# Causal mask of the diagonal score block: added by VectorE in PSUM instead of by a TensorE matmul

## The chip, the core and the metric

The kernel runs on one core of one Trainium2 chip. The core has five instruction streams that run side by side and wait for each other through semaphores: PE (TensorE, matmuls, with its weight loads shown apart as PEld), DVE (VectorE), ACT (ScalarE), POOL (GpSimd) and SP (which here issues the DMA transfers). Matmul results land in PSUM, everything else stands in SBUF. The metric is the device time of one execution in microseconds.

## What is computed

Two layers, each an attention-like part and a channel-mixing part with a layer normalisation behind each. The change touches the first part of the first layer alone:

```
def _L0_attn_ref(x, W):                      # x: 8 sequences x 1024 tokens x 128
    kv = x @ W.T
    K, V = (kv[..., :d], kv[..., d:])
    causal = jnp.tril(jnp.ones((n, n), dtype=bool))
    mask = jnp.where(causal, jnp.float32(0.0), -jnp.inf).astype(x.dtype)
    scores = jnp.einsum('bqd,bkd->bqk', x, K) + mask
    attn = jax.nn.softmax(scores, axis=-1)
    return x + jnp.einsum('bqk,bkd->bqd', attn, V)
...
x = _layernorm(x + _L0_attn_ref(x, L0_attn_W), axis=-1)
x = _layernorm(x + _L0_ffn_ref(x, ...), axis=-1)       # channel mixing
x = _layernorm(x + _L1_attn_ref(x, ...), axis=-1)      # a state-space scan
x = _layernorm(x + _L1_ffn_ref(x, ...), axis=-1)       # three blocks of two linears
```

## The kernel before

There are three phases in a row: attention with channel mixing (up to about 310 us), the scan (to about 960 us), the last channel part. Only the first contains the change.

The first phase loops over the batch, `iteration(i, ...)`, for i = 0 to 8. In iteration i the attention of sequence i runs together with the channel mixing of sequence i-1 (`channel`) and with the last normalisation of sequence i-2 (`older`). So iteration 0 has attention alone, iteration 1 attention and channel mixing, iterations 2 to 7 all three (these six are the steady ones), iteration 8 no attention. Each engine has its order written out by hand; nothing is reordered at run time, and an engine whose next instruction waits holds all that stands behind it.

Inside an iteration PE first transposes x (L552), makes the keys (L560, into the PSUM tensor `score[0]`) and the values (L564, into `score[1]`). Then come ten steps s = 0 to 9. With q a block of 128 query rows, step s holds on PE the scores of q = s, then `weigh_values` of q = s-2, then `transpose_probs` of q = s-1, and between them pieces of channel mixing (`EARLY` and `LATE`, L59 and L60). The scores of q go into `score[q % 2]`: L577 makes the part left of the diagonal, L579 the diagonal block of 128x128, and L580 adds the mask to that block with a third matmul, of a bf16 identity (`ident16`) and a bf16 mask (0 on and under the diagonal, -1e30 above it), which accumulates in PSUM and then raises `scored`.

The chain of one q is: PE scores (L577, L579, L580) -> DVE row maximum `find_max` (L751) -> ACT exponential with row sum (L720, two instructions) -> PE transposes of the probabilities (L591) -> copies of them to SBUF, even groups by ACT (L729), odd ones by DVE (L771) -> PE product with the values (L599) -> DVE `combine` (L759) and statistics (L776). The two score tensors are in turn, so the scores of q also wait for the exponential of q-2.

Beside this chain DVE does the statistics and normalisation of the older sequence (L801, L807, L814), the inputs of channel mixing `xk` and `xr` (L782), and gates (L788, L794). ACT does channel mixing's copies, ReLU (L691) and gate (L696). The second ReLU-input matmul (L619, `channel_piece` n = 3, at step 6) may not overwrite `mix` before the first ReLU (L691) has read it.

Ahead of the loop DVE casts the mask and the identity to bf16 (L913, L914), and PE waits for both (`consts`, L668) before its first transpose.

Of the kernel before, what the change touches and what calls it, by code (L numbers as in the profile page):

```python
# [6 lines left out]
BF16 = mybir.dt.bfloat16  # L7
I32 = mybir.dt.int32
ALU = mybir.AluOpType
# [3 lines left out]
P = 128  # L13
BATCH = 8
T = 1024
CH = T // P
# [19 lines left out]
def chunk(c):  # L36
    return slice(c * P, (c + 1) * P)
# [306 lines left out]
def attention_phase(nc, d, keep):  # L344
# [6 lines left out]
    with ExitStack() as ctx:  # L351
        def sb(name, shape, dt=F32):
            return ctx.enter_context(nc.sbuf_tensor(name + "_sb", shape, dt))

        def ps(name, cols):
            return ctx.enter_context(nc.psum_tensor(name, [P, cols], F32))

        def sem(name):
            return ctx.enter_context(nc.semaphore(name))

        ident, x_all, pr = keep["ident"], keep["x_all"], keep["projections"]
        a_log, a_pos, pick32 = sb("a_log", [P, N]), sb("a_pos", [P, N]), sb("pick32", [K3, 2 * N])
        rows32, f_rows32 = sb("rows32", [96, 2, P]), sb("f_rows32", [96, LINEARS, P])
        q, scale = sb("q", [P, LINEARS, P], I32), sb("scale", [P, LINEARS, P])
        lora_a, lora_b = sb("lora_a", [RANK, LINEARS, P]), sb("lora_b", [RANK, LINEARS, P])
        w_key, w_val = sb("w_key", [P, P]), sb("w_val", [P, P])
        w_r, w_k, w_v = sb("w_r", [P, P]), sb("w_k", [P, P]), sb("w_v", [P, P])
        mu = sb("mu", [P, 2])
        w_mean, row_mean = sb("w_mean", [P, BLOCKS]), sb("row_mean", [96, BLOCKS])
        mask32, mask, ident16 = sb("mask32", [P, P]), sb("mask", [P, P], BF16), sb("ident16", [P, P], BF16)  # L370
        minus_half = sb("a_minus_half", [P, CH])
        xin, xx = sb("xin", [P, CH, P]), sb("xx", [P, CH, P])
        xT, kT, val = sb("xT", [P, T]), sb("kT", [P, T]), sb("val", [P, CH, P])
# [11 lines left out]
        score = [ps("score0", T), ps("score1", T)]  # L385
# [6 lines left out]
        minus_made = sem("minus_made")  # L392
        act_settled = sem("a_act_settled")
        zero_made = sem("zero_made")
        consts = sem("consts")
        x_in = sem("x_in")
        xx_made = sem("xx_made")
        xT_ready = sem("xT_ready")
# [5 lines left out]
        scored = sem("scored")  # L404
# [41 lines left out]
        block = ctx.enter_context(nc.Block())  # L446

        x_dram = d["L0_attn_x"].rearrange("b (c p) d -> p b c d", p=P)
        weights = [(ident[:], d["ident"]), (w_key[:], d["w_key"]), (w_val[:], d["w_val"]), (mask32[:], d["mask"]),
                   (w_r[:], d["w_r"]), (w_k[:], d["w_k"]), (w_v[:], d["w_v"]), (mu[:], d["mu"])]  # L450
        later = [(keep[name][:], d[name]) for name in
                 ("w_dt", "w_x", "w_z", "w_out", "w_bc", "b_bc", "b_dt", "b_x", "gamma", "beta", "f_cols")] + [
# [92 lines left out]
        def _(pe):  # L545
# [22 lines left out]
            def scores(i, q):  # L568
                if q < 2:

                    pe.wait_ge(v_copied if q else k_copied, 2 * i + 2)
                else:
                    pe.wait_ge(exp_done, CH * i + q - 1)
                s = score[q % 2]
                for lo in range(0, q * P, HALF):
                    hi = min(lo + HALF, q * P)
                    pe.matmul(s[:, lo:hi], xT[:, chunk(q)], kT[:, lo:hi], start=True, stop=True)  # L577

                pe.matmul(s[:, chunk(q)], xT[:, chunk(q)], kT[:, chunk(q)], start=True, stop=False)  # L579
                pe.matmul(s[:, chunk(q)], ident16[:], mask[:], start=False, stop=True).then_inc(scored, 1)  # L580

            def transpose_probs(i, q):
                pe.wait_ge(exp_done, CH * i + q + 1)
# [10 lines left out]
            def weigh_values(i, q):  # L594
                for g, _, _ in groups(q):
                    pe.wait_ge(odd_copied if g % 2 else even_copied, GROUPS // 2 * i + g // 2 + 1)
                wait(pe, combined, CH * i + q)
                for k in range(q + 1):
                    mm = pe.matmul(pv[:, 0:P], probsT[:, q % 2, chunk(k)], val[:, k, :], start=k == 0, stop=k == q)  # L599
                mm.then_inc(pv_done, 1)  # L600
# [38 lines left out]
            def iteration(i, attend, channel):  # L639
                if attend:  # L640
                    transpose_x(i)
                    keys_values(i)
                for s in range(CH + 2):
                    if attend and s < CH:
                        scores(i, s)
                    if channel:
                        for n in EARLY.get(s, ()):
                            channel_piece(i - 1, n)
                    if attend and s >= 2:
                        weigh_values(i, s - 2)  # L650
                    if attend and 1 <= s <= CH:
                        transpose_probs(i, s - 1)
                    if channel:
                        for n in LATE.get(s, ()):
                            channel_piece(i - 1, n)
                    if not attend:
                        for n in PIECES.get(s, ()):
                            if n == 4:
                                pe.wait_ge(later_in, 16 * len(later))
                                pe.wait_ge(x2_ready, CH)  # L660
                                pe.wait_ge(exp_done, CH * BATCH)
                            if n == 9:
                                pe.wait_ge(picks, 4)
                                pe.wait_ge(rows_made, 5)
                            pr.on_tensor(pe, score[1], x_all[:, 0], 0, n)

            pe.wait_ge(weights_in, 16 * len(weights))
            pe.wait_ge(consts, 2)  # L668
            iteration(0, True, False)
            iteration(1, True, True)  # L670
            with pe.Fori(2, BATCH) as i:
# [76 lines left out]
        def _(dve):  # L748
            def find_max(i, q):
                dve.wait_ge(scored, CH * i + q + 1)  # L750
                dve.tensor_reduce(negmax[:, q % 2:q % 2 + 1], score[q % 2][:, 0:(q + 1) * P], AX.X, ALU.max,  # L751
                                  negate=True).then_inc(max_found, 1)

# [116 lines left out]
            def iteration(i, attend, channel, older):  # L870
# [6 lines left out]
                for s in range(CH + 2):  # L877
                    if attend:
                        if s < CH:
                            find_max(i, s)  # L880
                        if 1 <= s <= CH:
                            invert(i, s - 1)
                        if s >= 2:
                            combine(i, s - 2)
                        if 1 <= s <= CH:
                            copy_odd(i, s - 1)
                        if s >= 2:
                            sum_up(i, s - 2)

                    if older and s < 3:  # L890
                        sum_up2(b - 1, THIRDS[s])
                    if older and s == 3:
                        aggregate(b - 1, stats2, summed2, mv2, mv2_ready)
                    if older and 5 <= s < 8:
                        normalise_x2(b - 1, THIRDS[s - 5])
                    if channel and s in (4, 5):
                        mix_inputs(b, s == 5)
                    if channel and s == 8:
                        apply_gate(b, 0)
                        add_x1(b, 0)  # L900
                    if not attend and s in (0, 7):
                        later_weights(s == 7)
                    if not attend:
                        for n in DVE_PIECES.get(s, ()):
                            pr.on_vector(dve, score[1], 0, n)
# [4 lines left out]
                    add_x1(b, 1)  # L910

            dve.wait_ge(weights_in, 16 * len(weights))
            dve.tensor_copy(mask[:], mask32[:]).then_inc(consts, 1)  # L913
            dve.tensor_copy(ident16[:], ident[:]).then_inc(consts, 1)  # L914
            iteration(0, True, False, False)
            iteration(1, True, True, False)
            with dve.Fori(2, BATCH) as i:
# [588 lines left out]
def build(nc, d):  # L1506
    with ExitStack() as ctx:
        keep = keep_on_chip(nc, ctx)
        attention_phase(nc, d, keep)
        keep["output"] = Output(nc, ctx, keep)  # L1510
        ssm_phase(nc, d, keep)
        ffn_phase(nc, d, keep)
# [44 lines left out]
```

## Time and profile before

| | |
|---|---|
| median of 3 runs | 1125.57 us (1124.78 to 1127.31) |
| profiled execution | 1127.75 us, of which the span of instructions is 1125.7 us |
| PE busy | 843.3 us (75%), 4844 matmuls |
| DVE busy | 954.0 us (85%), 1400 instructions |
| ACT busy | 588.7 us (52%), 794 |
| POOL busy | 688.8 us (61%), 474 |
| mean granted TensorE clock | 0.886 of full speed; 1.00 in the stretches of the attention loop |
| key matmul L560 first issued, iterations 3 to 7 | 108.03, 142.16, 176.29, 210.4, 244.5 us |

A busy share over the whole span mixes the three phases. For this change the stretch that counts is one steady iteration of the first phase, from one key matmul to the next. A row of the timeline has start, duration, engine, line, operation, output<-inputs and shapes, a count where neighbours are merged, and in brackets the idle time of the engine before it and who ended that.

### The profile page before, as it was taken

To read this page: it belongs to the slowest core of one execution; us is meant where nothing else is said; L and a number is where in the kernel's file an instruction comes from. 1 tells how busy PE (TensorE), PEld (TensorE's weight loads), DVE (VectorE), ACT (ScalarE), POOL (GpSimd) and SP (SyncE) were. 2 spreads that over 40 slices of the span, in tenths; PEclk is the share of its full clock that TensorE was granted. 3 is DMA by queue.
4 is the path that set the end of the run, shared out by engine and by line. 5 is a ranking of instruction groups with operands and counts; after the bars stand their busy time and mean duration, and the time that the engine had idled before them with its cause. 6 is when DMAs were issued, how large, how long until landed. Compare 5 with 4: busy or idle time off the path is not lost. (4 is left out here: it accounts for less than half of the span.)

```text
span 1125.7 us, 15167 instructions
## 1 busy us (share of the span) xinstructions
PE 843.3 (75%) x4844; PEld 609.5 (54%) x4844; DVE 954.0 (85%) x1400; ACT 588.7 (52%) x794; POOL 688.8 (61%) x474
## 2 busy tenths in 40 slices
PE   7899999999647667766767575676576665899995
PEld 5777877778314344443444353443453444687674
DVE  3566777767579999999999999999999999677774
ACT  3444444344456555556457456546555542456666
POOL 0334344333459876767778599568667774467656
PEclk9999999999868878889789789788888776999998
DMA  3000000000000000000000000000000000000001
GB/s 102 20 20 1 19 19 19 19 0 0 1 19 1 0 20 20 1 0 20 1 0 19 0 19 0 0 19 0 0 0 0 0 1 1 1 10 29 29 29 56
DMA packets 21171, 14.35 MB, mean 13 GB/s; under 512 B 2118, under 2 KB 19913, under 8 KB 21132
## 3 DMA queue, kind: packets, MB, share of 16 engines
q1 hardware_dynamic: 21132, 13.86, 3.9%
q8 instruction: 21, 0.34, 0.1%
q14 instruction: 18, 0.15, 0.0%
HBM read 5.99 MB, written 4.19 MB: 9 GB/s over the span
## 5 line engine op out<-in xcount | busy, mean ns | idle before, releaser
L1007 POOL TENSOR_TENSOR xb_sb<-u_sb,bn_sb 128x1024 f32<-128x1024 f32 x128 | 443.2, 3484 | 147.9 <-ACT bn_sb L1098 100.9
L1139 DVE TENSOR_TENSOR_SCAN h_sb<-a_sb,xb_sb 128x1024 f32<-128x1024 f32 x128 | 372.5, 2911 | 5.3 <-POOL xb_sb L1007 5.3
L1098 ACT ACTIVATE bn_sb<-b_bank 128x1024 f32<-128x1024 f32 x128 | 131.0, 1024 | 242.5 <-PE b_bank L1044 240.4
L1050 PE MATMUL c_bank<-bc_sb,pick_sb 96*128 (+1 forms) x256 | 96.8, 468 | 191.9 <-DVE hc_sb L1147 191.6
L1060 PEld LDWEIGHTS y<-ident_sb,hc_sb 128*128 128x128 f32 x1024 | 155.2, 172 | 37.8 <-issue 22.3
L1060 PE MATMUL y<-ident_sb,hc_sb 128*128 128x128 f32 x1024 | 171.7, 324 | 0.9 <-DVE yz_sb L314 0.9
L1050 PEld LDWEIGHTS c_bank<-bc_sb,pick_sb 96*128 96x128 bf16 x256 | 18.9, 105 | 254.5 <-DVE hc_sb L1147 247.3
L1147 DVE TENSOR_TENSOR hc_sb<-h_sb,c_bank 128x1024 f32<-128x1024 f32 x128 | 152.5, 1191 | 3.6 <-PE c_bank L1050 3.4
L1107 ACT ACTIVATE a_sb<-dt_sb,a_neg_sb 128x1024 f32 (+1 forms) x128 | 145.8, 1140 | 0.0
L1044 PE MATMUL b_bank<-bc_sb,pick_sb 96*128 (+1 forms) x256 | 94.7, 458 | 6.6 <-ACT bn_sb L1098 4.8
L720 ACT ACTIVATE probs_sb<-score,negmax_sb 128x128 f32<-128x128 f32 (+3 forms) x64 | 47.4, 740 | 78.4 <-DVE negmax_sb L751 78.3
L599 PE MATMUL pv<-val_sb,probsT_sb 128*128 128x128 f32 x576 | 78.5, 281 | 5.4 <-ACT probsT_sb L729 4.2
L502 POOL TENSOR_SCALAR var_eps_sb<-mv_sb 128x8 f32<-128x8 f32 x15 | 4.1, 275 | 127.4 <-DVE mv_sb L807 126.8
L599 PEld LDWEIGHTS pv<-val_sb,probsT_sb 128*128 128x128 f32 x576 | 69.8, 191 | 13.8 <-ACT probsT_sb L729 8.8
L751 DVE TENSOR_REDUCE negmax_sb<-score 128x1 f32<-128x128 f32 (+3 forms) x64 | 48.2, 753 | 22.7 <-PE score L580 21.8
L577 PE MATMUL score<-kT_sb,xT_sb 128*128 128x512 f32 (+3 forms) x160 | 58.3, 470 | 4.0 <-DVE val_sb L875 4.0
L331 DVE TENSOR_SCALAR x_all_sb<-res_sb,s_mv_sb,s_rstd_sb 128x128 f32 (+1 forms) x64 | 59.8, 994 | 0.0
L1044 PEld LDWEIGHTS b_bank<-bc_sb,pick_sb 96*128 96x128 bf16 x256 | 28.4, 114 | 50.0 <-issue 21.7
L1292 POOL TENSOR_TENSOR f_rstd_sb<-f_var_eps_sb,f_minus_half_sb 128x4 f32<-128x4 f32 x48 | 48.5, 1011 | 4.0
L759 DVE SCALAR_TENSOR_TENSOR att_sb<-pv,rinv_sb,xx_sb 128x128 f32<-128x128 f32 x64 | 22.2, 346 | 27.3 <-PE pv L599 25.1
L591 PE MATMUL turn<-ident_sb,probs_sb 128*128 128x128 f32 x288 | 42.3, 274 | 0.6
L1459 DVE TENSOR_REDUCE f_ss_sb<-sq_sb 128x4 f32<-128x512 f32 x48 | 32.6, 679 | 7.9 <-ACT sq_sb L1406 7.5
(206 smaller groups left out, 1640.7 us busy)
## 6 DMA issues: line engine op xcount, KB each, us to landing
xin_sb<-L_attn_x SPq DMA_DIRECT2D x8, 512.0 KB, 3.3
out<-out_sb SPq DMA_DIRECT2D x16, 256.0 KB, 2.2
x_sb<-x_all_sb SPq DMA_DIRECT2D x7, 512.0 KB, 2.9
q_sb<-q SPq DMA_DIRECT2D x1, 384.0 KB
scale_sb<-scale SPq DMA_DIRECT2D x1, 384.0 KB
lora_a_sb<-lora_a SPq DMA_DIRECT2D x1, 96.0 KB
lora_b_sb<-lora_b SPq DMA_DIRECT2D x1, 96.0 KB
ident_sb<-ident SPq DMA_DIRECT2D x1, 64.0 KB, 3.1
```

Source lines behind the costliest of these rows:

```text
L331: dve.tensor_scalar(rows[:, c, :], self.res[:, c, :], self.mv[:, c, 0:1], self.rstd[:, c:c + 1], ALU.subtract, ALU.mult).then_inc(self.x3_ ...
L577: pe.matmul(s[:, lo:hi], xT[:, chunk(q)], kT[:, lo:hi], start=True, stop=True)
L599: mm = pe.matmul(pv[:, 0:P], probsT[:, q % 2, chunk(k)], val[:, k, :], start=k == 0, stop=k == q)
L1007: pool.tensor_tensor(xb[:, n % DEEP, :], slot(u, b), bn[:, n % DEEP, :], ALU.mult).then_inc(xb_ready, 1)
L1044: mm = pe.matmul(b_bank[:, half(f)], pick[:, k, :], slot(bc, b)[:, half(f)], start=True, stop=True)
L1050: mm = pe.matmul(c_bank[:, half(f)], pick[:, N + n, :], slot(bc, i)[:, half(f)], start=True, stop=True)
L1060: mm = pe.matmul(y[:, chunk(c)], hc[:, k % 2, chunk(c)], ident[:], is_transpose=True, start=k == 0 and c % HC == 0, stop=k == N - 1, skip_ ...
L1098: act.activation(bn[:, n % DEEP, :], b_bank[:], ACT.Copy).then_inc(b_copied, 1)
L1107: act.activation(a[:, n % DEEP, :], slot(dt, b), ACT.Exp, scale=a_neg[:, k:k + 1]).then_inc(a_ready, 1)
L1139: dve.tensor_tensor_scan(h[:, n % 4, :], a[:, n % DEEP, :], xb[:, n % DEEP, :], 0.0, ALU.mult, ALU.add).then_inc(scanned, 1)
L1147: dve.tensor_tensor(hc[:, n % 2, :], h[:, n % 4, :], c_bank[:], ALU.mult).then_inc(hc_ready, 1)
L1292: pool.tensor_tensor(rstd[n][:], var_eps[n][:], minus_half[:], ALU.pow).then_inc(rstd_ready, 1)
```

## The change

The matmul L580 goes, and L579 closes its own accumulation and raises `scored`. On DVE `find_max` gets a `tensor_tensor` add ahead of the maximum: diagonal block in PSUM plus the f32 mask in SBUF, written back in place to PSUM. The maximum then waits on DVE's own semaphore `masked`. The two casts ahead of the loop go, and PE's wait for them.

```
@@ PE, scores @@
-                pe.matmul(s[:, chunk(q)], xT[:, chunk(q)], kT[:, chunk(q)], start=True, stop=False)
-                pe.matmul(s[:, chunk(q)], ident16[:], mask[:], start=False, stop=True).then_inc(scored, 1)
+                pe.matmul(s[:, chunk(q)], xT[:, chunk(q)], kT[:, chunk(q)], start=True, stop=True).then_inc(scored, 1)
@@ PE, ahead of the loop @@
             pe.wait_ge(weights_in, 16 * len(weights))
-            pe.wait_ge(consts, 2)
@@ DVE, find_max @@
                 dve.wait_ge(scored, CH * i + q + 1)
+                dve.tensor_tensor(score[q % 2][:, chunk(q)], score[q % 2][:, chunk(q)], mask[:], ALU.add).then_inc(masked, 1)
+                dve.wait_ge(masked, CH * i + q + 1)
                 dve.tensor_reduce(negmax[:, q % 2:q % 2 + 1], score[q % 2][:, 0:(q + 1) * P], AX.X, ALU.max,
                                   negate=True).then_inc(max_found, 1)
@@ DVE, ahead of the loop @@
             dve.wait_ge(weights_in, 16 * len(weights))
-            dve.tensor_copy(mask[:], mask32[:]).then_inc(consts, 1)
-            dve.tensor_copy(ident16[:], ident[:]).then_inc(consts, 1)
```

On DVE, in a steady iteration at steps 0 to 2, the instructions stood so before (`negmax` is the row maximum, `stats` with `mixed` the older sequence's statistics, REGISTER_ALU and ISA prepare a semaphore's value or an address):

```order
L875 COPY val_sb<-score 128x512
L750 ISA
L751 TENSOR_REDUCE negmax_sb<-score 128x1
L799 ISA
L801 BN_STATS stats_sb<-mixed_sb 128x6 x3
L750 REGISTER_ALU
L751 TENSOR_REDUCE negmax_sb<-score 128x1
L764 RECIPROCAL rinv_sb<-rowsum_sb 128x1
L801 BN_STATS stats_sb<-mixed_sb 128x6 x3
L750 REGISTER_ALU
L751 TENSOR_REDUCE negmax_sb<-score 128x1
```

and stand so now:

```order
L875 COPY val_sb<-score 128x512
L748 ISA
L749 TENSOR_TENSOR score<-score,mask_sb 128x128
L751 TENSOR_REDUCE negmax_sb<-score 128x1
L799 ISA
L801 BN_STATS stats_sb<-mixed_sb 128x6 x3
L748 REGISTER_ALU
L749 TENSOR_TENSOR score<-score,mask_sb 128x128
L751 TENSOR_REDUCE negmax_sb<-score 128x1
L764 RECIPROCAL rinv_sb<-rowsum_sb 128x1
L801 BN_STATS stats_sb<-mixed_sb 128x6 x3
```

Each maximum has an addition right ahead of it, and nothing stands between the two that could fill the time of the new wait.

On PE, in a steady iteration at steps 0 to 2 (scores of q = 0, 1 and 2, transposes L591 and product with the values L599 of q = 0), before:

```order
L579 MATMUL score<-kT_sb,xT_sb 128x128
L580 MATMUL score<-mask_sb,ident_sb 128x128
L577 MATMUL score<-kT_sb,xT_sb 128x128
L579 MATMUL score<-kT_sb,xT_sb 128x128
L580 MATMUL score<-mask_sb,ident_sb 128x128
L583 REGISTER_ALU
L591 MATMUL turn<-ident_sb,probs_sb 128x128
L577 MATMUL score<-kT_sb,xT_sb 128x256
L579 MATMUL score<-kT_sb,xT_sb 128x128
L580 MATMUL score<-mask_sb,ident_sb 128x128
L596 REGISTER_ALU
L599 MATMUL pv<-val_sb,probsT_sb 128x128
```

and now:

```order
L579 MATMUL score<-kT_sb,xT_sb 128x128
L577 MATMUL score<-kT_sb,xT_sb 128x128
L579 MATMUL score<-kT_sb,xT_sb 128x128
L582 REGISTER_ALU
L590 MATMUL turn<-ident_sb,probs_sb 128x128
L577 MATMUL score<-kT_sb,xT_sb 128x256
L579 MATMUL score<-kT_sb,xT_sb 128x128
L595 REGISTER_ALU
L598 MATMUL pv<-val_sb,probsT_sb 128x128
```

PE loses one instruction of each q and nothing else moves. From there on line numbers in the changed file are one or two lower (L591 is L590, L599 is L598).

## Rows read from the trace of the kernel before

**Rows 1.** Windows: one steady iteration; stretch, its length, busy us (instructions) of PE, PEld, DVE, ACT, POOL, clock
```profile
142.16:176.29 34.13, 32.76 (x224) 26.71 (x225) 24.78 (x78) 14.84 (x33) 13.95 (x19) 1.00 0.05 15
```

**Rows 2.** Waits of PE, 12 to 276 us: total us, times, longest
```profile
PE pv L599 <- ACT probsT_sb L729: 4.2, 10, 0.9
```

**Rows 3.** Timeline of a steady iteration, steps 0 to 2
```profile
146.57 0.28 DVE L751 TENSOR_REDUCE negmax_sb<-score 128x1 f32<-128x128 f32 x1
146.77 0.67 DVE L801 BATCH_NORM_STATS2 stats_sb<-mixed_sb 128x6 f32<-128x128 f32 x3
...
147.33 0.19 ACT L720 ACTIVATION_READ_ACCUMULATOR probs_sb<-score,negmax_sb 128x1 f32 x1
147.51 0.42 DVE L751 TENSOR_REDUCE negmax_sb<-score 128x1 f32<-128x256 f32 x1
147.57 0.14 PEld L591 LDWEIGHTS turn<-ident_sb,probs_sb 128*128 128x128 f32 x1 [0.32 <-ACT probs_sb L720]
...
148.59 0.27 ACT L729 ACTIVATE probsT_sb<-turn 128x128 f32<-128x128 f32 x1
...
148.91 0.30 PEld L599 LDWEIGHTS pv<-val_sb,probsT_sb 128*128 128x128 f32 x2 [0.53 <-ACT probsT_sb L729]
...
149.60 0.35 DVE L759 SCALAR_TENSOR_TENSOR att_sb<-pv,rinv_sb,xx_sb 128x128 f32<-128x128 f32 x1 [0.33 <-PE pv L599]
```

**Rows 4.** Timelines of DVE, ACT and PE, same iteration, steps 4 to 6
```profile
153.51 0.83 DVE L751 TENSOR_REDUCE negmax_sb<-score 128x1 f32<-128x640 f32 x1 [0.77 <-PE score L580]
...
156.66 0.95 DVE L751 TENSOR_REDUCE negmax_sb<-score 128x1 f32<-128x768 f32 x1
...
159.16 0.60 ACT L691 ACTIVATE relu_sb<-mix 128x512 f32<-128x512 f32 x1
...
159.91 1.10 PE L619 MATMUL mix<-xk_sb,w_k_sb 128*128 128x512 f32 x2
```

**Rows 5.** Timelines of PE, DVE, ACT and PEld, same iteration, steps 7 and 8
```profile
165.23 0.22 PE L580 MATMUL score<-mask_sb,ident_sb 128*128 128x128 bf16 x1
165.29 1.56 PE L599 MATMUL pv<-val_sb,probsT_sb 128*128 128x128 f32 x12
...
165.49 1.23 DVE L751 TENSOR_REDUCE negmax_sb<-score 128x1 f32<-128x1024 f32 x1 [1.29 <-PE score L580]
...
168.00 0.59 ACT L729 ACTIVATE probsT_sb<-turn 128x512 f32<-128x512 f32 x1
...
168.64 1.53 PEld L599 LDWEIGHTS pv<-val_sb,probsT_sb 128*128 128x128 f32 x13 [0.33 <-ACT probsT_sb L729]
```

**Rows 6.** DVE operations near the added one: two page groups, two timeline rows
```profile
L1147 DVE TENSOR_TENSOR hc_sb<-h_sb,c_bank 128x1024 f32<-128x1024 f32 x128 | 152.5, 1191 | 3.6 <-PE c_bank L1050 3.4
...
L759 DVE SCALAR_TENSOR_TENSOR att_sb<-pv,rinv_sb,xx_sb 128x128 f32<-128x128 f32 x64 | 22.2, 346 | 27.3 <-PE pv L599 25.1
...
282.10 0.42 DVE L821 TENSOR_TENSOR rows_sb<-rows_sb 96x256 f32<-96x256 f32 x1
...
305.27 0.94 DVE L858 TENSOR_TENSOR w_sb<-score,w_sb 128x768 f32<-128x768 f32 x1
```

**Rows 7.** Timeline of DVE: an instruction that waits for the one before it
```profile
174.24 0.35 DVE L759 SCALAR_TENSOR_TENSOR att_sb<-pv,rinv_sb,xx_sb 128x128 f32<-128x128 f32 x1 [0.47 <-PE pv L599]
174.62 0.29 DVE L776 BATCH_NORM_STATS2 stats_sb<-att_sb 128x6 f32<-128x128 f32 x1
175.07 0.64 DVE L807 BATCH_NORM_AGGREGATE mv_sb<-stats_sb 128x2 f32<-128x6 f32 x8 [0.16 <-DVE stats_sb L776]
```

**Rows 8.** Timeline, start of the program
```profile
6.58 0.23 DVE L913 CAST mask_sb<-mask_sb 128x128 bf16<-128x128 f32 x1 [6.58 <-DMA mu_sb<-mu]
...
7.05 1.94 PE L552 MATMUL turn<-ident_sb,xin_sb 128*128 128x128 f32 x8 [7.05 <-DVE ident_sb L914]
```

**Rows 9.** Timeline of PE, iterations 0 and 1
```profile
17.00 0.49 PE L599 MATMUL pv<-val_sb,probsT_sb 128*128 128x128 f32 x2 [0.32 <-ACT probsT_sb L729]
...
33.05 1.83 PE L599 MATMUL pv<-val_sb,probsT_sb 128*128 128x128 f32 x14 [0.88 <-ACT probsT_sb L729]
...
48.77 0.71 PE L599 MATMUL pv<-val_sb,probsT_sb 128*128 128x128 f32 x4 [0.37 <-DVE probsT_sb L771]
```

More of the change, by code:

```diff
@@ L369, in attention_phase @@
         w_mean, row_mean = sb("w_mean", [P, BLOCKS]), sb("row_mean", [96, BLOCKS])
-        mask32, mask, ident16 = sb("mask32", [P, P]), sb("mask", [P, P], BF16), sb("ident16", [P, P], BF16)
+        mask = sb("mask", [P, P])
         minus_half = sb("a_minus_half", [P, CH])
@@ L394, in attention_phase @@
         zero_made = sem("zero_made")
-        consts = sem("consts")
+        masked = sem("masked")
         x_in = sem("x_in")
@@ L448, in attention_phase @@
         x_dram = d["L0_attn_x"].rearrange("b (c p) d -> p b c d", p=P)
-        weights = [(ident[:], d["ident"]), (w_key[:], d["w_key"]), (w_val[:], d["w_val"]), (mask32[:], d["mask"]),
+        weights = [(ident[:], d["ident"]), (w_key[:], d["w_key"]), (w_val[:], d["w_val"]), (mask[:], d["mask"]),
                    (w_r[:], d["w_r"]), (w_k[:], d["w_k"]), (w_v[:], d["w_v"]), (mu[:], d["mu"])]
@@ L577, in scores @@
                     pe.matmul(s[:, lo:hi], xT[:, chunk(q)], kT[:, lo:hi], start=True, stop=True)
-                pe.matmul(s[:, chunk(q)], xT[:, chunk(q)], kT[:, chunk(q)], start=True, stop=False)
-                pe.matmul(s[:, chunk(q)], ident16[:], mask[:], start=False, stop=True).then_inc(scored, 1)
+                pe.matmul(s[:, chunk(q)], xT[:, chunk(q)], kT[:, chunk(q)], start=True, stop=True).then_inc(scored, 1)
             def transpose_probs(i, q):
@@ L667, in _ @@
             pe.wait_ge(weights_in, 16 * len(weights))
-            pe.wait_ge(consts, 2)
             iteration(0, True, False)
@@ L750, in find_max @@
                 dve.wait_ge(scored, CH * i + q + 1)
+                dve.tensor_tensor(score[q % 2][:, chunk(q)], score[q % 2][:, chunk(q)], mask[:], ALU.add).then_inc(masked, 1)
+                dve.wait_ge(masked, CH * i + q + 1)
                 dve.tensor_reduce(negmax[:, q % 2:q % 2 + 1], score[q % 2][:, 0:(q + 1) * P], AX.X, ALU.max,
@@ L912, in _ @@
             dve.wait_ge(weights_in, 16 * len(weights))
-            dve.tensor_copy(mask[:], mask32[:]).then_inc(consts, 1)
-            dve.tensor_copy(ident16[:], ident[:]).then_inc(consts, 1)
             iteration(0, True, False, False)
```

## The prediction

> **What bounds the kernel now.** The page says DVE 85% and PE 75%, which would speak for taking work from PE only if DVE had room; but that is a mean over three phases. The change lies in the first phase, so I read the windows of one steady iteration first, then who waits for whom on PE, then the timeline of that iteration, engine by engine. The windows [rows 1] are to be read so: of 34.13 us PE is busy 32.76, DVE 24.78, ACT 14.84. PE is the bound there, DVE has 9.35 us idle in each iteration. By the windows alone the change is a gain: a PE instruction goes, and DVE has time to spare.
>
> The waits of PE [rows 2] say where this is not the whole story. PE's idle time in front of the product with the values (L599) is ended by ACT's copy of the transposed probabilities, ten times, 4.2 us in all. That copy hangs on ACT's exponential, and the exponential on the row maximum of DVE. The timeline shows three places in a steady iteration where DVE's maximum is on PE's path:
>
> 1. Steps 0 to 2 [rows 3]. The exponential of q = 0 ends at 147.33 + 0.19 = 147.52, and the transpose L591 starts at 147.57: PE waited for it. The copy of q = 0 by ACT stands behind the exponential of q = 1, ends at 148.86, and L599 starts at 148.91.
> 2. Step 6 [rows 4]. The first ReLU (L691) stands on ACT behind the exponential of q = 5; it ends at 159.76, and the matmul L619 that overwrites its source starts at 159.91. DVE's maximum of q = 5 starts at 156.66, directly behind its earlier work.
> 3. Step 8 [rows 5]. The maximum of q = 7 starts at 165.49, 0.04 us after the scores end (165.23 + 0.22); ACT's copy of q = 6 stands behind that exponential, ends at 168.59, and L599 starts at 168.64.
>
> Between these places PE runs without a gap that matters. So an iteration is PE work plus three crossings through DVE and ACT, and the change lengthens each crossing while it shortens the PE work.
>
> **What goes.** L580 stands on PE from 165.23 to the start of L599 at 165.29 [rows 5]: 0.06 us of PE's time, though its own duration is 0.22 (matmuls are pipelined). I call this p = 0.06. The scores are also ready 0.06 us earlier. Bounds: 0.06 to 0.10, if the weight load counts in its place; 64 of them are 3.8 us at p.
>
> At the start PE waits for the two casts: DVE has the weights at 6.58, PE starts at 7.05 [rows 8]. Without the casts PE starts about 0.05 after 6.58: 0.4 us gained, once.
>
> **What comes.** 64 additions on DVE, 128x128 f32, PSUM and SBUF to PSUM. The trace has no such form. Two additions of another length give a slope: (0.94 - 0.42) / (768 - 256) = 1.02 ns a column [rows 6]. Taken down to 128 columns, L821 gives 0.42 - 0.13 = 0.29 us, L858 (one input in PSUM) 0.94 - 0.65 = 0.29, and the product L1147 (also PSUM) 1.191 - 0.914 = 0.28. None writes PSUM, so that price is unknown. I take 0.28. Below: the same 0.28, since no row gives a reason for less. Above: 0.35, which is L759, the dearest 128-column form with a PSUM input.
>
> The maximum now waits for the addition. Where a DVE instruction waits for the one before it, it starts 0.03 after its end (174.24 + 0.35 = 174.59, next at 174.62); one such pair took 0.16 (L807) [rows 7]. Where it doesn't wait, it starts 0.08 before that end (146.57 + 0.28 = 146.85, next at 146.77 [rows 3]). So the start of each maximum moves by c = 0.28 + 0.03 = 0.31 us; bounds 0.28 - 0.08 = 0.20 and 0.35 + 0.16 = 0.51. I take 0.31, since the pair L759 and L776 is of the same kind.
>
> The Trainium skill (VectorE: DVE Perf Modes, the section on the TRN2 errata) gives an f32 `tensor_tensor` as (N + 151) / 0.96 ns, which is 0.29 us for 128 columns, and 120 + N cycles for PSUM to SBUF, 0.26 us. The rows scaled above lie at 0.28 to 0.29; by the page's two figures c would be 0.32 or 0.29, and the steady iteration below would come to +1.27 or +1.12 in place of +1.22.
>
> **The path through a steady iteration**, all as shifts against the rows.
>
> - Place 1. The maximum of q = 0 starts right behind DVE's copy of the values, so nothing absorbs the addition: exponential and L591 shift by c = 0.31. On DVE the statistics behind it end at 146.77 + 0.67 = 147.44; with the usual overlap DVE could have started at 147.36 and started at 147.51 [rows 3], 0.15 of slack. The maximum of q = 1 shifts by 2c - 0.15 = 0.47, and with it the exponential, the copy and L599.
> - Step 2. `combine` waits for PE there (0.33 idle) [rows 3], and the additions of q = 1 and 2 use that up: DVE goes on at +0.47, not +0.78. The addition of q = 3 makes it 0.78 on DVE. But before the maximum of q = 4 DVE idled 0.77 for the scores [rows 4], so from there PE's shift counts again: 0.47, less 2p for q = 3 and 4, is 0.35.
> - Place 2. From 0.35 two additions follow in a closed DVE chain (maximum of q = 4, copy, `xk`, maximum of q = 5): 0.35 + 2c = 0.97. Exponential, copy, ReLU and the second L619 shift by 0.97. PE alone would be at 0.29, so it stands still 0.68 us more.
> - Place 3. One more p: 0.91. DVE idled 1.29 before the maximum of q = 7 [rows 5], enough for its own 0.97 + c. The addition of q = 7 is open: 0.91 + c = 1.22 for the exponential, the copy and L599.
> - Behind it (products of q = 6 and 7, the second half of the channel mixing, x of the next sequence) PE is the bound, and DVE's work waits for it. The shift stays.
>
> So a steady iteration grows by 5c - 3p - 0.15 (0.15 is the slack of place 1): 0.47 - 0.12 + 0.62 - 0.06 + 0.31 = 1.22 us. Six of them: 7.3 us.
>
> Iterations 0 and 1 have less on DVE. In iteration 0 PE waits for ACT before L599 at 17.00 and, by 0.88, at 33.05 [rows 9]. It has no channel mixing and no older sequence, so DVE has no backlog and the crossings add one c each, not two: about 0.25 at the first, one more c near the product of q = 2, less the p's of q = 5 to 7, one more c at 33.05. I take +0.6. In iteration 1 the product at 48.77 waits for DVE behind POOL [rows 9], which eats the first crossing; then as above with fewer additions in a row: +0.6.
>
> Sum: 7.3 + 0.6 + 0.6 - 0.4 = +8.1 us. The phases behind begin when this one ends, and all engines reach that point equally late, so I pass it on whole. The profiled execution took 1127.75 us with a span of 1125.7; it would become 1135.9 with 1133.8. The median of the runs lies 2.2 lower, at 1125.57, and becomes 1133.7.
>
> **Rivals.**
>
> - *Hidden addition, PE wins.* The additions go into DVE's 9.35 us of idle time, and PE's work of 3.8 us and the start's 0.4 are saved: 1125.57 - 4.2 = 1121.4 us. For it: windows. Against it: the three places, where the idle time lies elsewhere. It decides where c falls under about 0.07 (5c less than 0.33), and the lowest bound is 0.20. 5%.
> - *They cancel.* Some crossing is covered by what I don't see (place 2 needs every link of its chain to be late), and each iteration is even: 1125.6 us. 7%.
> - *A free wait.* The maximum starts behind the addition as behind any other neighbour, 0.08 before its end: c = 0.20, a steady iteration +0.67, six 4.0, the first two with 0.7 less the start's 0.4: +4.3, 1129.9 us. For it: rows without a wait. Against it: [rows 7]. 15%. The Trainium skill (VectorE: DVE Perf Modes, the section on the DRAIN you can't avoid) says that a semaphore between chained DVE instructions costs nothing extra; by that rule it is this case, and the pair in rows 7 speaks against it by about 0.1 us.
> - *A dear write.* Writing PSUM or waiting for that write costs more, c = 0.51: a steady iteration +2.2, six 13.3, the rest about 1.6: +14.9, 1140.5 us. No row shows a DVE write to PSUM. 8%.
>
> **Numbers.** The forecast has 65%, with its own range from 1131.5 to 1136. The range that should hold 8 in 10 goes from the free wait with a dearer PE slot (4.3 less some 0.8) to just over the dear write: 1129 to 1140.8. A change of 0.2% (2.25 us) is about what a measurement of this kernel can tell. Slower by more: 65 + 15 + 8 = 88%; within: 7%; faster: 5%.
>
> **What the profile of the changed kernel would show.** Key matmuls 35.3 us apart in steady iterations (34.13 now). The addition at 0.28 us and the maximum 0.03 behind its end. Maximum, ReLU and L599 as the enders of PE's idle time, with PE's wait at step 6 near 0.7 us where there is hardly one now. DVE 64 x 0.28 = 18 us busier, PE busier nowhere. From the end of the loop on, the same times shifted by 8 us. I am wrong if the addition takes over 0.35 or its wait over 0.1, or if L619 at step 6 does not shift with the maximum of q = 5.

## The result and the profile after

The changed kernel is slower: 1136.09 us median (1131.03 to 1142.37, 18 runs) against 1129.05 us (1124.78 to 1134.08, 18 runs) of the kernel before. The ratio is 1.0071, 95% interval 1.0052 to 1.0090. On 1125.57 us, the median the prediction started from, that is +8.0 us, by the interval +5.9 to +10.1; +8.1 was forecast. The two medians lie 7.0 apart. The profiled span went from 1125.7 to 1134.1 us, +8.4.

Where in the span the time came is told by key matmuls and by the matmul behind the loop (the first of the lora product, L676 before, L674 after):

| us | before | after | difference |
|---|---|---|---|
| first transpose on PE | 7.05 | 6.55 | -0.50 |
| first value matmul | 12.22 | 11.04 | -1.18 |
| from there to the key matmul of iteration 1 | 27.51 | 28.33 | +0.82 |
| iteration 1, key matmul to key matmul | 34.17 | 34.72 | +0.55 |
| a steady iteration | 34.13 | 35.50 | +1.37 |
| end of the loop | 277.41 | 285.83 | +8.42 |
| rest of the span | 848.3 | 848.3 | 0 |

In this pair of profiles the whole change is in the loop. That the rest of the span is equal to 0.1 us is chance: over the 13 profiles of this study it took 840.6 to 853.0 us. Of the -1.18 not more than 0.50 is shown to be the change's (the start, below). The windows of a steady iteration, answering to [rows 1]:

```profile
145.10:180.60 35.50, 32.35 (x216) 26.38 (x217) 26.73 (x86) 14.79 (x33) 13.73 (x19) 1.00 0.05 15
```

PE has less to do in it (32.35 for 32.76 us), DVE 1.95 more, and the iteration is 1.37 longer: PE is busy for 91% of it, 96% before. Who ends PE's idle time in the loop (12 to 285 us), answering to [rows 2]:

```profile
PE pv L598 <- ACT probsT_sb L727: 9.8, 18, 1.3
PE mix L618 <- ACT relu_sb L689: 5.0, 7, 0.7
PE score L577 <- DVE val_sb L875: 4.5, 8, 0.6
PE turn L590 <- ACT probs_sb L718: 3.5, 8, 0.5
```

The first was 4.2 us before. The second L619 (now L618) and the first transposes of step 1 (`turn`) are the places 2 and 1 of the prediction; both waits were too short to be listed before, and now come once in nearly every iteration. The wait for DVE's copy of the values was there before as well, with 4.0 us, so PE did not run without a gap between the three places. It is no fourth crossing of the change, since no addition stands ahead of that copy; the 0.06 us by which it grew in each iteration is the matmul L580 of q = 0 (in the iteration shown, PE idles 0.56 us there for 0.51; with both masks, where that matmul stays, the wait is 4.0 us as before).

The addition itself, and the maximum behind it, from DVE's timeline and its lines by form (busy, mean ns, idle before):

```profile
L749 DVE TENSOR_TENSOR score<-score,mask_sb 128x128 f32<-128x128 f32 x64 | 18.7, 292 | 16.8 <-PE score L579 16.8
```
```profile
149.51 0.29 DVE L749 TENSOR_TENSOR score<-score,mask_sb 128x128 f32<-128x128 f32 x1
149.84 0.29 DVE L751 TENSOR_REDUCE negmax_sb<-score 128x1 f32<-128x128 f32 x1
...
153.03 0.35 DVE L759 SCALAR_TENSOR_TENSOR att_sb<-pv,rinv_sb,xx_sb 128x128 f32<-128x128 f32 x1 [0.16 <-PE pv L598]
...
156.82 0.30 DVE L749 TENSOR_TENSOR score<-score,mask_sb 128x128 f32<-128x128 f32 x1 [0.36 <-PE score L579]
...
169.47 0.30 DVE L749 TENSOR_TENSOR score<-score,mask_sb 128x128 f32<-128x128 f32 x1 [1.24 <-PE score L579]
169.80 1.22 DVE L751 TENSOR_REDUCE negmax_sb<-score 128x1 f32<-128x1024 f32 x1
```

From the start of an addition to that of its maximum 0.33 us pass (149.51 to 149.84, 169.47 to 169.80): 0.29 to 0.30 of addition and 0.03 to 0.04 of wait. The same stretches show what DVE's idle time gave: before `combine` 0.33 became 0.16, before the maximum of q = 4 0.77 became 0.36, but before that of q = 7 1.29 [rows 5] stayed 1.24. There the addition starts when the scores come, so idle time ahead of it is no cover. Before the maximum of q = 4, the idle time covered what DVE was late by from q = 3.

PE's timeline shows the three crossings, answering to [rows 3 to 5]:

```profile
150.85 0.33 PE L590 MATMUL turn<-ident_sb,probs_sb 128*128 128x128 f32 x1 [0.48 <-ACT probs_sb L718]
...
152.34 0.49 PE L598 MATMUL pv<-val_sb,probsT_sb 128*128 128x128 f32 x2 [0.51 <-ACT probsT_sb L727]
...
163.94 1.10 PE L618 MATMUL mix<-xk_sb,w_k_sb 128*128 128x512 f32 x2 [0.74 <-ACT relu_sb L689]
...
172.96 1.83 PE L598 MATMUL pv<-val_sb,probsT_sb 128*128 128x128 f32 x14 [0.53 <-ACT probsT_sb L727]
```

Counted from the iteration's key matmul (142.16 before, 145.10 after) they come at

| | before | after | shift | predicted |
|---|---|---|---|---|
| transposes of q = 0 | 5.41 | 5.75 | 0.34 | 0.31 |
| product of q = 0 | 6.75 | 7.24 | 0.49 | 0.47 |
| second L619 | 17.75 | 18.84 | 1.09 | 0.97 |
| product of q = 6 | 26.48 | 27.86 | 1.38 | 1.22 |
| next key matmul | 34.13 | 35.50 | 1.37 | 1.22 |

### The profile page after: what moved, and what is told of

Same layout as the page of the kernel before. It is cut to its first block and busy times, and to the rows that moved or that the text cites. A ratio compares the mean times of both kernels' runs of the same rounds, so it can differ in the third digit from the quotient of the medians.

```text
span 1134.1 us, 15102 instructions
## 1 busy us (share of the span) xinstructions
PE 839.3 (74%) x4780; PEld 606.4 (53%) x4780; DVE 969.3 (85%) x1462; ACT 588.2 (52%) x794; POOL 687.4 (61%) x474
## 5 line engine op out<-in xcount | busy, mean ns | idle before, releaser
L598 PE MATMUL pv<-val_sb,probsT_sb 128*128 128x128 f32 x576 | 77.9, 280 | 9.8 <-ACT probsT_sb L727 9.8
L598 PEld LDWEIGHTS pv<-val_sb,probsT_sb 128*128 128x128 f32 x576 | 69.8, 191 | 17.8 <-ACT probsT_sb L727 13.3
L590 PE MATMUL turn<-ident_sb,probs_sb 128*128 128x128 f32 x288 | 42.3, 274 | 3.5 <-ACT probs_sb L718 3.5
L490 POOL TENSOR_TENSOR diff_sb<-x1T_sb 128x1024 f32<-128x1024 f32 x8 | 15.1, 1889 | 42.6 <-ACT x1T_sb L685 42.6
```

## The experiments

Whole times of single runs differ by several us from causes behind the loop: without the mask matmul (the first experiment) the loop ended 0.74 us earlier than in the profile of before, and the span was 4.0 us longer. The steady iteration repeats to 0.02 us; the exceptions are named below. All but one of the experiments are read from it, as time from key matmul to key matmul. This gives five of the six steady iterations, since iteration 8 has no key matmul. Each experiment has one profile, and all but the last have one whole time. In line numbers of the experiments on some additions and of those behind them L757 is the addition, L760 the maximum, L780 DVE's copy, L791 xk and xr, L604 the product.

**PE's part alone.** This kernel leaves out the mask of the diagonal block.

```
-                pe.matmul(s[:, chunk(q)], xT[:, chunk(q)], kT[:, chunk(q)], start=True, stop=False)
-                pe.matmul(s[:, chunk(q)], ident16[:], mask[:], start=False, stop=True).then_inc(scored, 1)
+                pe.matmul(s[:, chunk(q)], xT[:, chunk(q)], kT[:, chunk(q)], start=True, stop=True).then_inc(scored, 1)
```

> The kernel before without the mask matmul and with nothing in its place (no causal mask on the diagonal block; the casts and their wait stay). A steady iteration is measured from one key matmul to the next; it is 34.13 us before and 35.50 after. Theory of the three crossings: only the 0.06 us of the matmuls of q = 3, 4 and 7, and the 0.06 by which the scores of q = 1 are ready earlier, lie on the path: 4 x 0.06 = 0.24, so 33.89 us. Rival, PE's own work is the bound everywhere: 8 x 0.06 = 0.48 less, 33.65 us, or 8 x 0.10 = 0.8 less, 33.33 us, if the weight load counts.

Measured: 33.95 us, -0.18, for the 0.24 expected. The loop ended at 276.67 us, 0.74 earlier, of a start that was 0.58 later. Eight matmuls gave PE 0.61 us less busy time (32.15 for 32.76) and the iteration 0.18. So PE's sum does not set the time. That the 0.18 is the matmuls that stand behind the last wait of a stretch fits the sum; no run takes them away one by one.

**DVE's part alone.** The kernel before, with the addition and its wait ahead of each maximum.

```
+ON_DVE = (0, 1, 2, 3, 4, 5, 6, 7)
...
                 dve.wait_ge(scored, CH * i + q + 1)
+                if q in ON_DVE:
+                    dve.tensor_tensor(score[q % 2][:, chunk(q)], score[q % 2][:, chunk(q)], mask32[:],
+                                      ALU.add).then_inc(masked, 1)
+                    dve.wait_ge(masked, 8 * i + 1 * ON_DVE.index(q) + 1)
```

> The kernel before with its mask matmul on PE kept, and the addition with its wait on DVE as well (the mask is added twice, which changes no result). Theory of the crossings: 5 additions of 0.33 on the path less 0.15 of slack, 0.05 for xk: +1.55, so a steady iteration of 35.7 us, 0.2 over the changed kernel. Rival, DVE's time is hidden and PE's sum is what counts: 34.13 us as before. Rival, all eight matmuls count: 35.50 + 0.48 = 35.98 us.

Measured: 35.57 us, +1.44, so DVE's part makes all of the loss. It is 0.13 less than expected, and only 0.07 over the changed kernel: the matmuls of q = 3 and 4 save nothing once the additions are there (the second L619 comes 18.85 us into the iteration here, 18.84 in the changed kernel). That did not fit the path that I had predicted through step 4.

**Some additions only.** Here and below the mask of a q is added by DVE if q stands in `ON_DVE`, and by PE's matmul otherwise.

```
+ON_DVE = (2, 3, 6)
...
+                if q in ON_DVE:
+                    pe.matmul(s[:, chunk(q)], xT[:, chunk(q)], kT[:, chunk(q)], start=True, stop=True).then_inc(scored, 1)
+                else:
                     pe.matmul(s[:, chunk(q)], xT[:, chunk(q)], kT[:, chunk(q)], start=True, stop=False)
                     pe.matmul(s[:, chunk(q)], ident16[:], mask[:], start=False, stop=True).then_inc(scored, 1)
```

> Addition on DVE for q = 2, 3 and 6 alone, mask matmul on PE for the other five. Theory of the crossings: these three additions fall where DVE waits for PE soon after (q = 2 before combine, q = 3 before the maximum of q = 4, q = 6 before that of q = 7), so none is on the path, and one matmul (q = 3) goes from it: 34.07 us. Rival, DVE's load is what counts, whatever the place, 1.37 us over eight additions: 3 x 0.17 = 0.51, so 34.64 us.

Measured: 34.40 us, +0.27: neither. The miss is in one of the three. DVE's timeline of this run shows where, with POOL's beside it:

```profile
156.09 1.28 DVE L791 SCALAR_TENSOR_TENSOR xk_sb<-diff_sb,mu_sb,x1T_sb 128x1024 f32<-128x1024 f32 x1 [0.24 <-POOL diff_sb L492]
```
```profile
154.07 1.89 POOL L492 TENSOR_TENSOR diff_sb<-x1T_sb 128x1024 f32<-128x1024 f32 x1 [4.57 <-ACT x1T_sb L692]
```

`xk` waited for POOL's difference, which ended at 155.96 and waited itself for ACT's second copy of x1T. That copy stands on ACT behind the exponential of q = 3 and the copy of q = 2. So the addition of q = 3 delays exponential, x1T and difference, and the difference had almost no room: before, it ended 13.11 us into the iteration, and xk started at 13.31; where xk waits for it, it starts 0.13 behind its end, which leaves 0.07. In the changed kernel it is the same:

```profile
157.14 1.89 POOL L490 TENSOR_TENSOR diff_sb<-x1T_sb 128x1024 f32<-128x1024 f32 x1 [5.10 <-ACT x1T_sb L685]
```

It ends at 159.03, DVE's `xk` starts at 159.16, 14.06 into the iteration: +0.75.

The other five:

```
+ON_DVE = (0, 1, 4, 5, 7)
```

> Addition on DVE for q = 0, 1, 4, 5 and 7, mask matmul on PE for q = 2, 3 and 6. Theory of the crossings: all five are on the path: 5 x 0.33 + 0.05 - 0.15 = 1.55, less the matmuls of q = 4 and 7: +1.43, so 35.56 us, more than the changed kernel with all eight (35.50). Rival, DVE's load whatever the place: 5 x 0.17 = 0.86, so 34.99 us.

Measured: 35.41 us, +1.28. That is 0.15 under the sum of the crossings and 0.42 over a share of the load; the two halves make 0.27 + 1.28 = 1.55 for 1.44 with all eight additions beside all matmuls.

**Which way does the second crossing go?**

```
+ON_DVE = (0, 1, 2, 3, 5, 6, 7)
```

> Addition on DVE for every q but 4; q = 4 keeps its mask matmul on PE. Two ways for the second crossing: (A) the one predicted, a closed DVE chain from the maximum of q = 4 on, in which the additions of q = 4 and 5 count: without that of q = 4, xk is 0.33 - 0.06 earlier, and a steady iteration takes 35.50 - 0.3 = 35.2 us. (B) the additions of q = 0, 1 and 3 delay the exponential of q = 3 on ACT, behind it the second copy of x1T, with that POOL's difference (1.89 us), and so xk; that of q = 4 hides under POOL: 35.50 us, unchanged.

Measured: 35.56 us. (B): taking the addition of q = 4 away gains nothing (+0.06 to the changed kernel, with one matmul more on PE). DVE stood idle for 0.24 us before `xk`, until POOL's difference, in this run too. The first steady iteration of this run took 35.81 us and shows the same way by accident: there DVE's first copy (L780) started 0.23 us later than in the next iteration, the maximum of q = 4 was on time again (11.77 us after the key matmul in both), but POOL's difference came 0.24 late and the iteration was 0.24 longer. The way that I predicted is wrong at this step.

```
+ON_DVE = (2, 6)
```

> Addition on DVE for q = 2 and 6 alone, mask matmul for the other six. (B), in which q = 3 was the addition that cost 0.27 us in the run with q = 2, 3 and 6: none is left on the path, 34.13 us, to the hundredth as before, or up to 0.06 less. Rival, it is the number of additions that counts (0.27 over three): 34.31 us.

Measured: 34.13 us in each of the five: two additions, 0.65 us of DVE time, at no cost. With q = 3 beside them it was 34.40, so q = 3 is the one that cost 0.27. DVE's timeline shows what hides that of q = 2:

```profile
148.33 0.30 DVE L757 TENSOR_TENSOR score<-score,mask_sb 128x128 f32<-128x128 f32 x1
...
149.34 0.35 DVE L768 SCALAR_TENSOR_TENSOR att_sb<-pv,rinv_sb,xx_sb 128x128 f32<-128x128 f32 x1
```

`combine` (L768) comes as long after the key matmul as before, and its idle time of 0.33 us [rows 3] is gone. Here DVE's idle time lies behind the addition and hides it.

**One addition alone**, at three of the five places where the sum has one. Those of q = 0 and q = 1 were not made alone.

```
+ON_DVE = (4,)
```

> Addition on DVE for q = 4 alone. With POOL's difference not late, DVE's own chain decides xk: the scores are ready 0.06 earlier, the addition takes 0.33, so +0.27 and a steady iteration of 34.40 us, though the same addition cost nothing among the others (35.56 without it, 35.50 with it). Rival, an addition costs its share of DVE's load wherever it stands, 0.17: 34.30 us; or nothing, as it did there: 34.13 us.

Measured: 34.32 us, +0.19, for 0.27 expected. The rival's 34.30 lies as near, so this run does not decide by its number. DVE's timeline tells where 0.08 went:

```profile
154.77 0.82 DVE L760 TENSOR_REDUCE negmax_sb<-score 128x1 f32<-128x640 f32 x1
...
155.83 0.68 DVE L780 COPY probsT_sb<-turn 128x512 f32<-128x512 f32 x1
```

The maximum starts 11.63 us into the iteration (key matmul at 143.14), 0.28 later than before (11.35), the copy behind it 0.18 later (12.69 for 12.51). In the kernel before, the copy starts 0.35 after `combine` (154.32, then 154.67), here 0.25 (155.58, then 155.83): it had waited about 0.1 for its transposes, and that is used up. (This reading is of starts alone; no run moves the transposes.)

```
+ON_DVE = (5,)
```

> Addition on DVE for q = 5 alone, directly behind xk in DVE's queue, where an earlier end of the scores helps nothing: +0.33 whole, 34.46 us. Rival, share of the load: 34.30 us.

Measured: 34.46 us, as expected. By the share of the load it would be 34.30, and so for q = 7 below: these two decide against it.

```
+ON_DVE = (7,)
```

> Addition on DVE for q = 7 alone, where DVE idles 1.29 us before the maximum. Crossing at step 8: scores 0.06 earlier, addition 0.33: +0.27, 34.40 us. Rival, an addition that falls into DVE's idle time is hidden: 34.13 us or 0.06 less. Share of the load: 34.30 us.

Measured: 34.41 us (34.40 to 34.41). This is the clearest case against cover by idle time ahead:

```profile
167.60 0.30 DVE L757 TENSOR_TENSOR score<-score,mask_sb 128x128 f32<-128x128 f32 x1 [1.24 <-PE score L582]
```
```profile
171.09 1.08 PEld L604 LDWEIGHTS pv<-val_sb,probsT_sb 128*128 128x128 f32 x9 [0.72 <-ACT probsT_sb L734]
```

DVE had nothing to do for 1.24 us before the addition, and PE's wait at step 8 grew from 0.33 [rows 5] to 0.72 all the same.

If costs add up, the run with q = 0, 1, 4, 5 and 7 leaves 1.28 - 0.19 - 0.33 - 0.28 = 0.48 us for q = 0 and q = 1 together, an estimate. The changed kernel is 0.49 late at the product of q = 0, where only these two have come.

**The addition twice**, each with its wait.

```
+ON_DVE = (0, 1, 2, 3, 4, 5, 6, 7)
...
+                    dve.tensor_tensor(score[q % 2][:, chunk(q)], score[q % 2][:, chunk(q)], mask32[:],
+                                      ALU.add).then_inc(masked, 1)
+                    dve.wait_ge(masked, 16 * i + 2 * ON_DVE.index(q) + 1)
+                    dve.tensor_tensor(score[q % 2][:, chunk(q)], score[q % 2][:, chunk(q)], mask32[:],
+                                      ALU.add).then_inc(masked, 1)
+                    dve.wait_ge(masked, 16 * i + 2 * ON_DVE.index(q) + 2)
```

> The kernel before with its mask matmul replaced nowhere but the addition made twice on DVE for every q, each with its wait, and the matmul gone as in the changed kernel (the mask is added twice, no result changes): c goes from 0.33 to 0.66. By my formula 5c - 3p - 0.15 a steady iteration is at 34.13 + 2.97 = 37.10 us. Followed along the path with the slack of the changed kernel (0.16 before combine) gone, two more additions are laid open: up to 37.6 us. Rival, DVE's load over the whole iteration: twice 1.37, 36.87 us.

Measured: 37.24 us where the clock was at full, +3.11; the second set of additions costs 1.74 us an iteration, the first 1.37. Between the formula (37.10) and the upper figure (37.6), 0.37 over the share of the load. It tells less than the runs by place. Three of the six steady iterations took over 1 us more, which is told in the last section.

**The start.** One edit on the kernel before:

```
-            pe.wait_ge(consts, 2)
             iteration(0, True, False)
...
                 s = score[q % 2]
+                if isinstance(i, int) and i == 0 and q == 0:
+                    pe.wait_ge(consts, 2)
```

> The kernel before with nothing changed but PE's wait for the two casts, which stands ahead of the first scores in place of the first transposes. Steady iterations 34.13 us as before. If the early start is what made the changed kernel reach its first value matmul 1.18 us earlier (12.22 to 11.04), it does so here too, and the loop ends at 276.2 us in place of 277.41. If that gain came from the missing matmuls, only the 0.47 us of the start show. In the whole time 1 us or less: ratio 0.999, within what can be told.

Measured: first transpose at 6.53 us, first value matmul at 10.99, steady iterations 34.13, end of the loop at 276.17, all as expected. So the missing mask matmuls have no part in the gain; none of them stands ahead of the first value matmul. But the early start is shown to make only 0.50 of the 1.18 us. From PE's first transpose to its first value matmul it is 5.17 us in the kernel before, 4.49 in the changed kernel and 4.46 here, and between 4.31 (q = 2, 3 and 6) and 5.35 us (q = 7 alone) in the ten experiments that keep PE's wait where it was, with the same instructions on PE up to there: under 4.4 in three of them, over 5.3 in four. The stretch spreads by a whole microsecond from one execution to the next, and the two early starts lie inside that spread. So 0.68 us of the gain can be the draw of the one profile of the kernel before, and nothing here shows that the change made it. The whole time shows nothing: ratio 1.0002, interval 0.9983 to 1.0022. A better kernel did not come out of the study: this edit and the additions of q = 2 and 6 are the only parts of the change that were found to cost nothing, and neither gives a gain that can be measured.

## Why the prediction was right

The likeliest case was forecast and came: 1133.7 us on 1125.57, +8.1, against +8.0 by the ratio and +8.4 in the profiled span. The mechanism was right at two of the three places and in part at the third. Step by step:

- *The addition*: 0.28 us and 0.03 of wait, c = 0.31. Measured 0.29 to 0.30 and 0.03 to 0.04, c = 0.33. Scaling the slope of other lengths was good to 0.01, and writing PSUM had no price of its own. A free wait (c = 0.20) and a dear write (c = 0.51) both fall.
- *PE's 64 matmuls are hidden for the most part*: shown by the first experiment, 0.18 us an iteration and not 0.48. That is the 3p of the sum, but with the additions there only about one p is left (35.57 with the matmuls, 35.50 without). Hence "PE wins" had no ground. I gave it 5%, on the lowest bound of c.
- *Place 1*: right in mechanism and size, 0.34 and 0.49 for 0.31 and 0.47.
- *Place 2*: right in place and nearly in size, wrong in the way. I had xk shift through DVE alone, by 0.35 + 0.31 = 0.66 with the additions of q = 4 and 5 on the path. In fact it shifts by 0.75 through ACT and POOL, with those of q = 0, 1 and 3, and that of q = 4 is hidden under it. The two ways happen to cost nearly the same, since q = 3 took the part of q = 4. The run without q = 4 tells them apart. Of the 0.12 by which the second L619 came later than forecast, 0.09 are there when `xk` starts.
- *Place 3*: right. 1.38 - 1.09 = 0.29 for 0.25, and with q = 7 alone +0.28.
- *Between the places*: the text has PE run without a gap that matters. It waited there too, longest for DVE's copy of the values (0.51 us in the iteration shown, 0.56 after). That wait did not lengthen the iteration, but it swallows the matmul of q = 0.
- *Steady iteration*: +1.37 for +1.22. By the table of shifts 0.02 of the miss are there at the product of q = 0, 0.12 at the second L619 and 0.16 at the product of q = 6. Over six iterations 0.9 us too low.
- *Iterations 0 and 1*: +0.82 and +0.55 for +0.6 and +0.6. Off by 0.22 and 0.05, and not looked into.
- *The start*: -1.18 up to the first value matmul for -0.4. The wait that goes is 0.50, so the step was right within 0.1. The other 0.68 is in the key matmuls behind it, inside what they spread by from one execution to the next (the start, above). It covered most of the error of the steady iterations: 0.9 + 0.2 too low, 0.8 too high.

So the agreement to 0.1 us is luck: three terms were off by 0.9, 0.2 and 0.8 us with changing sign, the interval of the measured change is 4 us wide, and the rest of the span spreads by 12. Without the 0.68 the loop would have ended 9.1 us later, an estimate, and that is still inside the interval. What was right is the mechanism: the price is not DVE's load (of eight additions two cost nothing, that of q = 3 beside them 0.27, those of q = 4, 5 and 7 alone 0.19, 0.33 and 0.28) and not PE's load, but the latency of a chain that crosses PE's path in three places.

## What to carry to other kernels

In this loop idle time of an engine covered an added instruction only where it lay behind that instruction, in front of a later wait. Idle time ahead of it, spent on the same input, covered nothing: q = 2 with 0.33 us of idle behind it cost 0, q = 7 with 1.24 us ahead of it cost 0.28. Idle time behind is not enough by itself: q = 3 had 0.77 us of it on DVE and cost 0.27, through ACT and POOL.

To price a step that moves between engines, ask at each place whose wait ends last now and how much room the next one has, on every engine that the delayed instruction holds up by its place in a queue. The branch that I missed ran over two such engines (a copy queued on ACT behind the exponential, then POOL), and had 0.07 us of room.

Where later phases spread the whole time by several us, read an experiment from the period of the loop that it changes: 0.06 us of one matmul can be seen there.

## What was not expected of the hardware

**A slow start.** In the kernel before, the first four key matmul passes took 3.56 us, later ones 1.98; in the changed kernel, begun 0.46 us earlier, they took 2.85. In the ten experiments with the start of the kernel before, they took 2.70 to 3.78, and 2.82 with the wait moved. Weight loads of PEld in the kernel before show the pace:

```profile
9.84 0.34 PEld L560 LDWEIGHTS score<-xT_sb,w_key_sb 128*128 128x128 f32 x1 [0.52 <-ACT xT_sb L703]
10.69 0.34 PEld L560 LDWEIGHTS score<-xT_sb,w_key_sb 128*128 128x128 f32 x1 [0.52 <-issue]
```

They stand 0.85 us apart; in a steady iteration the same loads stand 0.43 apart. Half the pace is what the lower of the two levels, 1.2 GHz, would give, but the granted clock in the windows reads 1.00 there, so that it was the clock is inferred from the pace. After the change this pace ended earlier (9.37 to 10.18 is the last long step, then 0.43; before, the step from 10.69 to 11.54 is still a long one). Why it ended just then no run shows; it ended at different passes in runs with the same start.

**A lower clock behind longer waits.** With two additions, PE's waits at steps 1 and 2 grew to 0.82 and 0.84 us, and in three of the six steady iterations (the first, the second and the last) its pace halved just behind them. Windows of the first:

```profile
77.08:85.00 7.92, 5.69 (x32) 4.11 (x32) 5.33 (x18) 2.74 (x8) 6.42 (x12) 1.00 0.00 1
85.00:95.00 10.00, 9.91 (x57) 8.15 (x57) 8.49 (x31) 3.80 (x9) 3.73 (x3) 0.83 0.18 53
```

The stretch with a granted clock of 0.83 follows one in which PE was busy for 5.69 of 7.92 us. In the second and the last of the steady iterations the same stretch of 10 us read 0.86 and 0.85. The iterations took 38.53 and 38.39 us for 37.24, so it cost 1.29 and 1.15 us, and the last one 1.19 by its last `combine`. In between, three iterations had the same waits, with PE busy for 5.70 of 7.92 us, and kept 1.00, so the waits alone do not decide it, and what does no run shows. The changed kernel, with waits of 0.48 and 0.51 us, read 1.00 in all of its steady iterations.
